# Attention values: the value block stationary in four 32-column tiles, the transposed probabilities streaming

**Profiler page.** The page is one execution under the profiler, slowest core; times in us unless marked ns, Lnnn a source line. Parts: engine busy times, 40 slices in busy tenths (PEclk is TensorE's granted clock), DMA queues, the critical chain, the costliest instruction groups (busy, mean ns, idle before and its releaser), DMA issues.

```text
span 268.5 us, 5360 instructions
## 1 busy us (share of the span) xinstructions
PE 198.6 (74%) x1487; PEld 183.3 (68%) x1488; DVE 153.9 (57%) x520; ACT 117.3 (44%) x330; POOL 121.5 (45%) x225
## 2 busy tenths in 40 slices
PE   0687999999998979888533009979896989799200
PEld 0535999889897969877421009979896989699200
DVE  2589866898998892889887710222232223222045
ACT  1243353564573442446111004755665566545143
POOL 4378006025402764056557730665755566536400
PEclk9999579999999985899855555999999999979755
DMA  6996026018002800010001422121211121100095
GB/s 180 320 326 187 2 94 141 2 48 185 6 4 96 187 22 20 0 33 20 30 30 50 128 61 53 49 62 47 69 50 56 44 69 59 51 24 39 4 298 173
DMA packets 25363, 22.27 MB, mean 83 GB/s; under 512 B 3099, under 2 KB 20721, under 8 KB 25344
## 3 DMA queue, kind: packets, MB, share of 16 engines
q1 hardware_dynamic: 21359, 17.16, 23.0%
q0 software_dynamic: 2272, 4.22, 4.6%
q10 hardware_dynamic: 1712, 0.68, 1.0%
HBM read 14.61 MB, written 7.89 MB: 84 GB/s over the span
## 4 chain that ended last, share of the span: by engine, by line
PE 53%; DVE 21%; issue 9%; DMA 6%; POOL 3%; ACT 3%; DVEq 2%; ACTq 0%; POOLq 0%; SPq 0%
PE sc_ps L557 13%; PE pt_ps L568 13%; PE o_ps L492 9%; PE pt_ps L479 4%; POOL rows_by_expert L1095 3%; DVE smax L890 3%; DVE dif L894 3%; DVEq L254 2%; DMA w_in<-in_L_xattn_Wout_dram 2%; PE sc_ps L516 2%; DVE xn L771 2%; PE pt_ps L547 2%; PE m_ps L423 2%; PE sc_ps L466 2%; PE m_ps L416 1%
## 5 line engine op out<-in xcount | busy, mean ns | idle before, releaser
L1147 POOL DMA_INDIRECT expert_results<-yt,dest x39 | 38.7, 991 | 41.1 <-DVE yt L994 26.5
L713 ACT ACTIVATE dif<-sc_ps,w_now 128x128 f32<-128x128 f32 x156 | 44.5, 368 | 29.3 <-PE sc_ps L557 29.3
L568 PE MATMUL pt_ps<-w_sb,dif 128*128 x312 | 43.3, 283 | 4.9 <-issue 4.3
L994 DVE TENSOR_TENSOR yt<-pt_ps,b_bc 128x128 f32<-128x128 f32 x39 | 11.3, 291 | 62.0 <-PE pt_ps L568 62.0
L557 PE MATMUL sc_ps<-xgT,w_now 128*128 128x128 f32 x312 | 44.2, 288 | 3.4 <-DVE w_now L986 3.3
L568 PEld LDWEIGHTS pt_ps<-w_sb,dif 128*128 128x128 f32 x312 | 39.5, 198 | 6.1 <-issue 6.1
L557 PEld LDWEIGHTS sc_ps<-xgT,w_now 128*128 128x128 f32 x312 | 40.4, 202 | 4.3 <-ACT xgT L704 3.7
L492 PE MATMUL o_ps<-vblk,pT 128*128 128x64 f32 (+1 forms) x320 | 41.5, 290 | 0.0
L492 PEld LDWEIGHTS o_ps<-vblk,pT 128*128 128x128 f32 (+1 forms) x320 | 41.1, 210 | 0.0
L1095 POOL DMA_INDIRECT rows_by_expert<-rows,slot x24 | 23.8, 992 | 34.6 <-DVE slot L881 27.2
L657 ACT ACTIVATE pT<-pt_ps 128x512 f32<-128x512 f32 (+1 forms) x48 | 21.9, 489 | 27.7 <-PE pt_ps L479 26.9
(11 more groups left out here) (141 smaller groups left out, 263.7 us busy)
## 6 DMA issues: line engine op xcount, KB each, us to landing
q_rows<-q_parts_dram SPq DMA_DIRECT2D x12, 256.0 KB, 4.5
xg<-rows_by_expert SPq DMA_DIRECT2D x39, 64.5 KB, 1.8
w_sb<-in_L_ffn_W_dram SPq DMA_DIRECT2D x1, 2048.0 KB, 11.5
w_sb<-in_L_ffn_W_dram SPq DMA_DIRECT2D x4, 512.0 KB, 9.9
kblk<-expert_results SPq DMA_DIRECT2D x4, 512.0 KB, 5.4
q_parts_dram<-q_parts SPq DMA_DIRECT2D x3, 512.0 KB, 2.8
x_sb<-in_x_dram SPq DMA_DIRECT2D x4, 256.0 KB, 6.2
out_dram<-x_sb SPq DMA_DIRECT2D x4, 256.0 KB, 2.5
```

The costliest lines, as they stand in the source:

```text
L568: mm = pe.matmul(y_ps, hT[:, u, k * P:k * P + P], w2_sb[:, ds(ex, 1), k, :], start=k == 0, stop=k == KF - 1)
L713: a = act.activation(hT[:, u, k * P:k * P + P], up_ps[:, u, k * P:k * P + P], ACT.Relu, bias=w1_now[:, u, F + k:F + k + 1])
L1147: pool.indirect_dma_start(out=y_dram, out_offset=bass.IndirectOffsetOnAxis(ap=dest[:, r:r + 1], axis=0), in_=yt[:, r, :], in_offset=None, ...
```

**Old kernel.**

| | before |
|---|---|
| time, median of 3 runs | 266.87 us (263.72 to 269.07) |
| span of the profiled execution | 268.5 us |
| PE busy | 198.6 us (74%) |
| PE weight loads | 183.3 us (68%) |
| DVE busy | 153.9 us (57%) |
| ScalarE (ACT) busy | 117.3 us (44%) |
| GpSimd (POOL) busy | 121.5 us (45%) |
| chain that ended last | PE 53%, DVE 21%, issue 9%, DMA 6% |
| chain, lines of attention | PE scores L466 1%, turning L479 4%, values L492 9%; DVE maximum L890 3%, difference L894 3% |

**Reference program.**

```python
q = (layernorm(x) @ Wq.T).reshape(B, SQ, 16, 8)
kv = (ctx @ Wkv.T).reshape(B, 77, 2, 16, 8)
k, v = kv[:, :, 0], kv[:, :, 1]
att = softmax(einsum('bxhd,byhd->bhxy', q, k) * 8 ** -0.5, axis=-1)
a = einsum('bhxy,byhd->bxhd', att, v).reshape(B, SQ, 128)
x = x + tanh(g_xattn) * (a @ Wout.T + bout)
x = x + tanh(g_ffn) * mixture_of_experts(layernorm(x))   # top 2 of 8
```

**Modification.** Each chunk of turned probabilities now holds up to 103 keys of one group of four heads (a group has 4 x 77 = 308), so that chunk c of all four groups lies in one PSUM bank, and three chunks cover everything. In the value product the value block (103 keys x 32 channels of a group) is the stationary operand and the turned probabilities (103 keys x 128 queries) stream; group g writes the 32 output partitions that begin at 32 g. The result is thus already transposed. A second set of matmuls with a block of ones and zeros (`vmask`) as the stationary operand gives each head's sum on the same partitions as its channels. The DVE takes the reciprocal of these 128 x 128 sums and multiplies; the step "attn" and its copy on ScalarE fall away. The value projection makes three full blocks of 128 channels, and the mask constant grows from 30 to 384 columns.

```diff
@@ -26,13 +26,11 @@
 QD = GRP * HD
 UNITS = HEADS // (2 * GRP)
 HK = HEADS * KEYS
-CH = -(-HK // P)
-CROWS = [min(P, HK - P * c) for c in range(CH)]
-H0 = [P * c // KEYS for c in range(CH)]
-CHEADS = 3
-VW = HD + 1
+GK = GRP * KEYS
+CH = 3
+CLO = [0, 103, 206]
+CROWS = [103, 103, 102]
 NMIN = 64
-PTG = [range(0, 4), range(4, 8), range(8, CH)]
 
 E, F, KF = 8, 512, 4
 TOK = B * S
@@ -47,7 +45,7 @@
 U = 3
 
 
-_names = [("ident", P), ("upper", P), ("ones", P), ("kmask", GRP), ("klow", 1), ("qlow", 1), ("vmask", CH * CHEADS), ("ebase", E),
+_names = [("ident", P), ("upper", P), ("ones", P), ("kmask", GRP), ("klow", 1), ("qlow", 1), ("vmask", CH * D), ("ebase", E),
           ("expert", E), ("le", E * E), ("tile", NT * E), ("tile128", NT)]
 CC, _o = {}, 0
 for _n, _w in _names:
@@ -67,9 +65,8 @@
     put("kmask", p[:, None] % QD // HD == np.arange(GRP))
     put("qlow", np.where(p[:, None] // QD % 2, -1, 0))
     put("klow", np.where(p[:, None] >= P // 2, -1, 0))
-    head = (P * np.arange(CH)[None, :, None] + p[:, None, None]) // KEYS
-    want = np.array(H0)[None, :, None] + np.arange(CHEADS)
-    put("vmask", (head == want) & (head < HEADS))
+    head = (np.array(CLO)[None, :, None] + p[:, None, None]) // KEYS
+    put("vmask", head == np.arange(D)[None, None, :] % QD // HD)
     put("ebase", np.tile(REG * np.arange(E), (P, 1)))
     put("expert", np.tile(np.arange(E), (P, 1)))
     put("le", np.tile((np.arange(E)[None, :] <= np.arange(E)[:, None]).reshape(-1), (P, 1)))
@@ -102,7 +99,7 @@
         ident = C("ident")
         w_in = sb("w_in", [P, 4, D])
         wT = sb("wT", [P, 2 * D])
-        wvT = sb("wvT", [P, D + NMIN])
+        wvT = sb("wvT", [P, D])
         wg_sb = sb("wg_sb", [P, NMIN])
         gates = sb("gates", [P, 2])
         tg = sb("tg", [P, 2])
@@ -129,7 +126,7 @@
         kblk = sb("kblk", [P, B, HK], f32r)
         q_parts = sb("q_parts", [P, 2, S], f32r)
         q_rows = sb("q_rows", [P, 2, GROUPS, S], f32r)
-        vblk = sb("vblk", [P, B, CH, NMIN])
+        vblk = sb("vblk", [P, B, CH * D])
         stat1, mv1, rs1 = sb("stat1", [P, T, 6]), sb("mv1", [P, TILES, 2]), sb("rs1", [P, TILES])
         stat2, mv2, rs2 = sb("stat2", [P, T, 6]), sb("mv2", [P, TILES, 2]), sb("rs2", [P, TILES])
         half1, half2 = sb("half1", [P, TILES]), sb("half2", [P, TILES])
@@ -140,10 +137,9 @@
         smax = sb("smax", [P, 2, HEADS])
         dif = sb("dif", [P, 2, HK])
         prob = sb("prob", [P, 2, HK])
-        pT = sb("pT", [P, 2, CH * P])
-        rsum = sb("rsum", [P, HEADS])
-        attn = sb("attn", [P, T, D])
-        attnT = sb("attnT", [P, S])
+        pT = sb("pT", [P, 2, CH, GROUPS * P])
+        rsum = sb("rsum", [P, P])
+        attnT = sb("attnT", [P, 2, S])
         xs = sb("xs", [P, T, D])
         xsT = sb("xsT", [P, S])
         lg = sb("lg", [P, T, E])
@@ -282,15 +278,15 @@
 
 
         AHEAD = {(0, 1): [("xn", 1), ("stats1", 2)], (0, 2): [("q", 1)], (1, 1): [("k", 1)], (2, 1): [("v", 1)], (3, 2): [("norm1", 2)]}
-        BEHIND = {(0, 0): [("attn", -1)], (0, 1): [("route", -2)], (1, 0): [("rank", -2)], (1, 2): [("out", -1), ("stats2", -1)],
+        BEHIND = {(0, 1): [("route", -2)], (1, 0): [("rank", -2)], (1, 2): [("out", -1), ("stats2", -1)],
                   (2, 2): [("norm2", -1)], (3, 1): [("xs", -1)], (3, 2): [("logit", -1)]}
 
 
         g = B - 1
-        LAST = {(0, 0): [("attn", g - 1)], (0, 1): [("route", g - 2)], (0, 2): [("out", g - 1)], (1, 0): [("rank", g - 2)],
-                (1, 1): [("stats2", g - 1)], (2, 1): [("attn", g)], (2, 2): [("out", g), ("norm2", g - 1), ("stats2", g)],
+        LAST = {(0, 1): [("route", g - 2)], (0, 2): [("out", g - 1)], (1, 0): [("rank", g - 2)],
+                (1, 1): [("stats2", g - 1)], (2, 2): [("out", g), ("norm2", g - 1), ("stats2", g)],
                 (3, 0): [("roots", g), ("norm2", g)], (3, 1): [("xs", g - 1)], (3, 2): [("logit", g - 1)]}
-        FINISH = [("attn", g + 1), ("route", g - 1), ("out", g + 1), ("rank", g - 1), ("stats2", g + 1), ("roots", g + 1),
+        FINISH = [("route", g - 1), ("out", g + 1), ("rank", g - 1), ("stats2", g + 1), ("roots", g + 1),
                   ("norm2", g + 1), ("xs", g), ("logit", g), ("route", g), ("xs", g + 1), ("rank", g), ("logit", g + 1),
                   ("route", g + 1), ("rank", g + 1)]
 
@@ -416,19 +412,13 @@
                         mm = pe.matmul(m_ps[:, g * KEYS:g * KEYS + KEYS], wk_rep[:, g, :, :].rearrange("p a b -> p (a b)"),
                                        ctxT[:, b, 0, :], start=True, stop=True, skip_group_check=True)
                 elif name == "v":
-                    if b == 0:
-                        pe.wait_ge(set_p, 3)
                     for c in range(CH):
-                        o = P * c % KEYS
-                        mm = pe.matmul(m_ps[0:P, c * CHEADS * HD:c * CHEADS * HD + NMIN], ctxT[:, b, :, :].rearrange("p r k -> p (r k)")[:, o:o + P],
-                                       wvT[:, H0[c] * HD:H0[c] * HD + NMIN], start=True, stop=True, skip_group_check=True)
-                elif name in ("xn", "attn", "xs"):
-
-                    if name == "attn":
-                        pe.wait_ge(o_read, sum(PARCELS[b]))
-                    else:
-                        pe.wait_ge(xn_done if name == "xn" else xs_done, b + 1)
-                    src = {"xn": xn, "attn": attn, "xs": xs if b < B - 1 else rows_last[:, 0, :, 0:D]}[name]
+                        o = CLO[c] % KEYS
+                        mm = pe.matmul(m_ps[0:CROWS[c], c * D:c * D + D], ctxT[:, b, :, :].rearrange("p r k -> p (r k)")[:, o:o + CROWS[c]],
+                                       wvT[:], start=True, stop=True, skip_group_check=True)
+                elif name in ("xn", "xs"):
+                    pe.wait_ge(xn_done if name == "xn" else xs_done, b + 1)
+                    src = {"xn": xn, "xs": xs if b < B - 1 else rows_last[:, 0, :, 0:D]}[name]
                     ts = slice(0, T) if name == "xn" else at_parcel(b)[0]
                     for t in range(ts.start, ts.stop):
                         mm = pe.transpose(m_ps[:, t * P:t * P + P], src[:, t, :], ident)
@@ -437,12 +427,14 @@
                 elif name == "out":
                     if b == 0:
                         pe.wait_ge(wout_done, 1)
-                    ts = at_parcel(b)[0]
+                    ts, al = at_parcel(b)
+                    pe.wait_ge(o_read, al.stop)
                     for t in range(ts.start, ts.stop):
-                        mm = pe.matmul(m_ps[:, t * P:t * P + P], attnT[:, t * P:t * P + P], wT[:, D:], start=True, stop=True, skip_group_check=True)
+                        mm = pe.matmul(m_ps[:, t * P:t * P + P], attnT[:, al.start // T % 2, t * P:t * P + P], wT[:, D:], start=True, stop=True, skip_group_check=True)
                 elif name == "logit":
                     if b == 0:
                         pe.wait_ge(ld_wg, 16)
+                        pe.wait_ge(set_p, 1)
                     ts = at_parcel(b)[0]
                     for t in range(ts.start, ts.stop):
                         mm = pe.matmul(m_ps[:, t * NMIN:t * NMIN + NMIN], xsT[:, t * P:t * P + P], wg_sb[:], start=True, stop=True, skip_group_check=True)
@@ -467,16 +459,16 @@
                                        kblk[:, b, h:h + GRP * KEYS], start=True, stop=True)
                     mm.then_inc(sc_full, 1)
 
-            def turn_probs(n, groups):
+            def turn_probs(n, chunks):
 
                 pe.wait_ge(pr_done, n + 1)
-                for g in groups:
-                    cs = PTG[g]
-                    i = n * len(PTG) + g
+                for c in chunks:
+                    i = n * CH + c
                     if i >= 2:
                         pe.wait_ge(pt_read, i - 1)
-                    for k, c in enumerate(cs):
-                        mm = pe.transpose(pt_ps[0:CROWS[c], i % 2, k * P:k * P + P], prob[:, n % 2, c * P:c * P + CROWS[c]], ident)
+                    for g in range(GROUPS):
+                        lo = g * GK + CLO[c]
+                        mm = pe.transpose(pt_ps[0:CROWS[c], i % 2, g * P:g * P + P], prob[:, n % 2, lo:lo + CROWS[c]], ident)
                     mm.then_inc(pt_full, 1)
 
             def values(n):
@@ -486,12 +478,15 @@
                     pe.wait_ge(o_read, n)
                 if t == 0:
                     pe.wait_ge(m_read, M["v", b])
-                for g, cs in enumerate(PTG):
-                    pe.wait_ge(pt_read, n * len(PTG) + g + 1)
-                    for c in cs:
-                        mm = pe.matmul(o_ps[:, H0[c] * VW:H0[c] * VW + NMIN], pT[0:CROWS[c], n % 2, c * P:c * P + P],
-                                       vblk[0:CROWS[c], b, c, :],
-                                       start=c == 0, stop=c == CH - 1, skip_group_check=True)
+                for c in range(CH):
+                    k = CROWS[c]
+                    pe.wait_ge(pt_read, n * CH + c + 1)
+                    for g in range(GROUPS):
```

(45 more changed lines are left out.)

**Forecast.** PE and DVE were taken to bound the kernel in turn: 17 us on the PE plus 9 on the DVE, roughly half of 26 showing (+13), less about 1.5 at the start and dropped copies and clears, +11: 278 us, range 262 to 305.

**Outcome.** Change in run time: +3.1%.

The changed kernel takes 273.34 us (median of 4 runs, 271.83 to 274.88), against 267.75 us (4 runs, 263.72 to 269.07): slower, ratio 1.0309 with a 95% interval of 1.0245 to 1.0372. The ratio leaves out the executions of the kernel before that ran slower at a lower clock, its profiled one (span 268.5 us) among them, so it stands for a loss of about 8 us, where the two medians differ by 5.6 us and the two profiled spans by 4.5 us.

What follows compares the result with a forecast made beforehand.

Steps and rivals of the forecast that it cites:

- +17 us on the PE: Attention on the PE: value product, turnings and value projection together cost about +1.1 us a tile, 17 us in all.
- +9 on the DVE: Reciprocal on the DVE: 128 instead of 16 elements per partition, about 0.8 us, +0.55 a tile, 9 us in all.
- half of which was to reach the end: PE and DVE alternate in the chain of waits, so roughly half of the added 26 us shows, +13.
- 1.5 us at the start: Start of the kernel: the first value projection stood in the chain with 2.18 us; about 1.5 us given back.
- half of the serial time: Value product: 24 matmuls, 7.0 us one after another, overlap to 3.5 us a tile, so +1.3 us.
- The other terms: PE per tile: twelve transposes for ten +0.3 us, attention's transpose gone about -0.2, smaller value projection -0.3.
- The stated way to the other side: Column tiles fully side by side, value product about 1.8 us, reciprocal nearly free: 259 us; faster by over 2% given 0.14.

**Why the prediction was right in its time and wrong in its reasons.**

The forecast was 278 us, slower, from +17 us on the PE and +9 on the DVE, half of which was to reach the end, less 1.5 us at the start. The kernel took 273.34 us, slower by 3.09%. It lay in the range, and the direction held, but only one of the three terms, the reciprocal, was right; that the sum came near is in part luck.

**Main cause.** The sums now stand on the same 128 partitions as the channels, for 128 queries each, so the DVE takes 128 reciprocals per partition and tile instead of 16: 952 ns instead of 255, 11 us over the 16 tiles, on the engine that is busiest once the PE is lighter. With 16 reciprocals only and all else as changed the kernel took 267.33 us: 6.0 us of the loss, and the stretch from the first reciprocal to the last fell from 99.1 to 92.9 us. A second, smaller term is the place of the mask constant, 384 columns instead of 30, which was loaded ahead of the context: with the mask in a later transfer of its own the kernel took 271.65 us, 1.7 us less. With both away it took 265.2 us, the time of the kernel before on the same chip (264.99), so the two together account for the loss. The 1.7 us are near the noise, and the path by which they come is not shown.

**The PE's term had the wrong sign: the step that failed.** It was argued that the two records of one f32 matmul follow each other on a column tile (32 output partitions), that therefore half of the serial time remains, and that the value product grows from 2.18 to 3.5 us. It shrank to 1.3 us: eight records, four matmuls on four column tiles, take 0.22 us. With four records in a row on one column tile it was still 0.22 us, so a tile's own sequence does not hold up the others, and all four worked at once. Two things were missed: the overlap is four and not two, and one matmul on a column tile takes 0.22 us, two records 0.11 us apart, where 0.29 us was taken over from the full matmuls; 24 x 0.22 / 4 gives the 1.3 us. The Trainium skill, "TensorE: Matmul & The Clock Gate", section "Measured speedup vs the span model", gives 2.38 times for three column tiles; this trace shows more for four, 1.16 us against 0.22 for four matmuls of 128 columns, though the full ones also load four times the weights. The other terms were right in size: twelve turnings of the probabilities at 0.13 us, and the value projection 0.82 us in place of 2.34. Together the PE lost 0.9 + 0.2 + 0.4 - 0.3 = 1.2 us a tile of queries by records at full clock, where +1.1 was forecast; its busy time in the whole profile, in part at the lower clock, fell by 12.7 us, 0.8 a tile.

**Why the lighter PE bought nothing.** Even without the two costs above the kernel was level with the one before (265.2 against 264.99 us). The gain was turned into waiting. From 34 to 125 us the PE's waits went from 5.8 to 17.1 us, 11.0 of them for the DVE and 2.9 for queries reloaded from DRAM, while the DVE was busy for 81.9 of 91 us. When the value matmuls were done three times (21 us more of PE work in all, reckoned at full clock) the kernel took 275.5 us, only 2.2 more. The granted clock had fallen with the work: mean 0.856 to 0.870 in the changed kernel, 0.887 to 0.903 in the runs of the kernel before that took under 267 us beside the experiments, 0.894 to 0.901 with the work put back. How much of the lost gain was clock and how much the DVE's pace was not separated.

**The reciprocal was sized a little low.** From 255 ns for 16 elements against an addition's 191 ns for 32 it was put at 0.8 us; it measured 0.952, so +0.70 us a tile and not +0.55. That half of such time reaches the end held: 6.0 of 11.2 us. In the kernel before, the same reciprocal alone made the stretch from the first to the last reciprocal 8.2 us longer (its one run at a like clock took 271.49 us, against 264.99), so more than half.

**The start gave nothing back.** The smaller value projection was to give 1.5 us back, and a cost of the larger constant was left out. The first reciprocal starts at 34.98 us and not at 32.70. Three other profiles with this same start (16 reciprocals, reordered matmuls, more PE work) have it at 33.31, 32.61 and 33.15 us, and the kernel before with the wide reciprocal at 33.23. So the start differs by about 2 us from one execution to another, the kernel after is level or up to 2 us later, and the forecast 1.5 us is not to be seen. Why it is not stays open.

**Why the sum came out near all the same.** The forecast +8.5 us for the PE (half of 17) was really about 0, and the forecast -1.5 for the start was between 0 and +2. The reciprocal's half was forecast at 4.5 and was 6.0. The PE's error was thus partly made up for by errors of the other two terms the other way, which is luck. The stated way to the other side (259 us) needed column tiles fully side by side and a reciprocal that is nearly free. The first came true and the second did not; yet with only 16 reciprocals the kernel still took 267.33 us, so that way also failed in what it took a lighter PE to be worth.

**What to carry to other kernels.**

A change that moves a result into another layout also changes the shape of what the other engines do on it: count the elements per partition of every operation behind it, above all of a reciprocal, before counting matmuls. A gain on one engine is worth at most its lead over the next busiest one, which here was 84 against 75 us of 91, and can be worth less: here it bought nothing that the runs could tell. Compare the starts of several executions before giving a microsecond of start-up to a change: here they differed by 2.4 us with the same start.

**What the runs showed of the hardware.**

- Four 32-column tiles with 103 rows and 128 streamed f32 columns each run fully at once: 0.22 us for four matmuls (eight records, each tile starting one every 0.11 us), and the order of issue over the tiles makes no difference (0.22 us with four records in a row on one tile).
- The DVE's reciprocal costs 6.2 ns per element of a partition from PSUM, (952 - 252) / 112, and as much when it was put into the kernel before (956 ns), where a multiplication of 128 elements takes 291 ns altogether.
- Less work on the PE came with less granted clock: 0.91 from 34 to 125 us in the changed kernel, and 0.98 with the extra matmuls.
- The query projection at the start took 5.15 to 6.73 us in the eight profiles, whatever the kernel.
